# A decoder layer's last feed-forward part: tiles in pairs, W_up's product transposed

## The chip, the core and the metric

The kernel is one program on one core of a Trainium2 chip. The metric is the device time of one execution in microseconds. PE is TensorE, DVE is VectorE, ACT is ScalarE, POOL is GpSimd; SP issues most of the DMAs.

## What is computed

A decoder layer over 4 x 512 tokens of width 512, all in fp32. Three sublayers, each followed by x = layernorm(x + sublayer(x)):

```python
x = _layernorm(x + attn(x, w_qkv, b_qkv, w_o, b_o))         # 16 heads, causal
x = _layernorm(x + experts_by_token_id(x, ctx))             # g = silu(x C_e^T), u = x C_e^T, y = (g u) C_e^T
# third sublayer, the one that the change touches
logits = einsum('bsd,ed->bse', x, W_gate)                   # 8 gates
rw = softmax(top_k(logits, 2).values)
shared = einsum('bsd,od->bso', relu(einsum('bsd,od->bso', x, W_up)), W_down)
expert = einsum('bsd,do->bso', x, W_expert)
x = _layernorm(x + shared + rw.sum(-1, keepdims=True) * expert)
```

## The kernel before

Every large product is made in three matmuls of rounded fp32 (`three`, L544 to L546): each operand is split into a high and a low part, and high x high, high x low and low x high are summed in PSUM. So whatever is used as an operand is first rounded by ACT ("hi") and then its rest is taken by DVE ("lo"). D is 512, so a product over D has KT = 4 slices of 128, and a product of one tile of 128 tokens with a 512x512 matrix is 12 matmuls of 512 columns, or 24 of 256.

The order of work is written out by hand for each engine, with semaphores between them. The attention comes first. The last stage runs from about 470 us and has two parts. The first part runs over SORTED = 19 tiles of tokens sorted by expert: `z_part`, `gated`, `gu_transposes`, `y_part`, then `second_sum` and `second_scale` (sum and layer norm on DVE, with `second_root` on POOL), and a scatter of the rows to x2_rows in DRAM. Its loads (`load_x1`) go round four buffers in `rows`.

The second part, the one that is changed, runs over NTILE = 16 tiles. For each tile, `f_slot` on PE (L863) puts in this order: the first half of the product with W_expert and W_gate, 12 matmuls of 260 columns (`e_part`, bank C0); the transposes of the hidden rows (`hid_transposes`, L833, bank B1); the second half of the expert product (bank C1); the transposes of the next tile's x (`x2_transposes`, L825, bank B0); W_down's product (`d_part`, bank den); W_up's product of the next tile (`u_part`, bank A1). On the other engines, per tile:

- ACT: `tile_relu` (L1059, bank A1 to `hid` in SBUF), `g_tile_hi` (L1046, high part of the transposed hidden rows), `tile_gate` (two sigmoids, L1064 and L1065), `x_tile_hi` (L1042, high part of the transposed x of the next tile).
- DVE (`f_slot`, L1632): `third_sum` of the previous tile (add L1608, statistics L1610, L1612), `third_scale` (L1620), `gate_weight` (L1577 to L1581), `g_tile_lo` (L1543), `gated_expert` twice (L1590 to L1599), `x_tile_lo` (L1539).
- POOL: `third_root` (L1235, L1237), then `store`, an indirect DMA of the tile's rows (L1242). There is one output buffer: `third_scale` waits for the previous store to land.
- SP: `load_x2` (L523), two buffers in `probsB`, a load waits for the rows to be scattered and for its buffer.

At the seam, where the first part ends, PE has: `z_part` of tile 18, `x2_transposes` of tile 0, `y_part` of tile 17, `gu_transposes` of tile 18, `u_part` of tile 0, `y_part` of tile 18, then the first `f_slot`. DVE has there `second_sum` and `second_scale` of tiles 17 and 18 and then its first `f_slot`. Names such as `num`, `den`, `A`, `B`, `C` in the rows are PSUM banks; `arena` is the SBUF area that holds weights and all high and low parts; `rope` holds `hid`, `vv` the output buffer, `rden` the sum of the third sublayer, `rows` the ring of the first part.

Of the kernel before, what the change touches and what calls it, by code (L numbers as in the profile page):

```python
# [94 lines left out]
def decoder_layer(nc, x, itok, ctx, w_qkv, b_qkv, w_o, b_o, w_up, w_down, w_gate, w_expert, const, out):  # L95
# [7 lines left out]
    x2_2 = x2_rows.rearrange("(t q p) r -> t q p r", p=P, q=2)  # L103

    with ExitStack() as stack:
# [76 lines left out]
        gu, sq, silu, hid = rope[:, 0, 0, 0, :], rope[:, 0, 0, 1, :], rope[:, 0, 1, 0, :], rope[:, 0, 1, 1, :]  # L182
# [5 lines left out]
        x2_ring = [probsB_flat[:, k * (D + 1):(k + 1) * (D + 1)] for k in range(2)]  # L188
# [69 lines left out]
        x2_loaded = [sem(f"x2_loaded{k}") for k in range(2)]  # L258
        u_done, relu_done = sem("u_done"), sem("relu_done")
# [158 lines left out]
        def _(sp):  # L418
# [122 lines left out]
        def _(pe):  # L541
# [231 lines left out]
            z_bank, u_bank, y_bank, d_bank = ringA[0], ringA[1], num, den  # L773
# [932 lines left out]
```

## Time and profile before

| | us |
|---|---|
| median of 3 runs | 763.14 |
| the three runs | 758.93, 763.14, 763.40 |
| the profiled execution, own time | 757.67 |
| its span, first to last instruction | 755.9 |

| engine | busy us of the span | share |
|---|---|---|
| PE, matmuls | 692.1 | 92% |
| PE, weight loads | 532.1 | 70% |
| DVE | 476.4 | 63% |
| ACT | 284.7 | 38% |
| POOL | 251.9 | 33% |

The mean granted clock of PE over the span is 0.978 of full speed. Starts of matmuls are recorded; their ends are modelled, and a matmul row lasts longer than the step to the next one. So the pace of PE is read from the differences of starts. A row of weight loads (PEld) runs beside the matmuls.

### The profile page before, as it was taken

What the parts mean: (1) busy time and instruction counts of PE and PEld (TensorE: products, weight loads), DVE (VectorE), ACT (ScalarE), POOL (GpSimd) and SP (SyncE); (2) the same over time, 40 slices, a digit from 0 to 9 for tenths busy, and PEclk for the clock granted to TensorE, in tenths of its full rate; (3) what the DMA queues carried; (4) which work ended last, traced back from release to release, by engine and by line L of the source; (5) the groups of instructions that cost most, each with busy time, mean ns of one, the idle gap of its engine ahead of it and who ended that gap; (6) DMA issues with size and microseconds to landing.
All of it is one profiled execution on the core that took longest, in us unless ns stands there. A gap on an engine that the chain in (4) does not pass through costs nothing.

```text
span 755.9 us, 13990 instructions
## 1 busy us (share of the span) xinstructions
PE 692.1 (92%) x4272; PEld 532.1 (70%) x4273; DVE 476.4 (63%) x1300; ACT 284.7 (38%) x523; POOL 251.9 (33%) x301
## 2 busy tenths in 40 slices
PE   8689998998999999899998767899999999999994
PEld 7566665676755776576765446788888888888883
DVE  5978775667766566866678627466666655555553
ACT  4335544514644434555246514333333212222220
POOL 4824443335154324333351224032222321111111
PEclk9879999999999999999999999999999999999998
DMA  7492588305351313633055713032333011111110
GB/s 232 94 309 49 164 156 208 85 1 140 73 167 38 84 41 100 190 88 84 0 154 138 253 70 113 15 81 70 82 81 101 32 55 57 56 56 57 62 48 28
DMA packets 45545, 73.92 MB, mean 98 GB/s; under 512 B 12343, under 2 KB 14519, under 8 KB 45504
## 3 DMA queue, kind: packets, MB, share of 16 engines
q1 hardware_dynamic: 40512, 60.81, 30.8%
q0 software_dynamic: 4128, 12.64, 4.6%
q8 instruction: 16, 0.26, 0.1%
q10 hardware_dynamic: 864, 0.00, 0.1%
q14 instruction: 25, 0.20, 0.1%
HBM read 30.37 MB, written 18.68 MB: 65 GB/s over the span
## 4 chain that ended last, share of the span: by engine, by line
PE 73%; DVE 10%; issue 6%; POOL 4%; ACT 3%; DMA 2%; SPq 1%; POOLq 0%; DVEq 0%; ACTq 0%
PE A L544 11%; PE A L546 10%; PE A L545 10%; PE B L616 5%; PE num L655 5%; PE den L655 4%; PE C L640 4%; PE num L546 2%; PE num L544 2%; PE num L545 2%; PE den L544 2%; DMA arena<-rope 2%; PE den L546 2%; PE den L545 2%; PE C L546 2%
## 5 line engine op out<-in xcount | busy, mean ns | idle before, releaser
L544 PE MATMUL A<-arena 128*128 128x512 f32 (+2 forms) x460 | 172.6, 375 | 9.9 <-DVE arena L1327 4.1
L1293 DVE CUSTOM_DVE_ANT_0 B<-B,cst 128x128 f32<-128x128 f32 (+3 forms) x256 | 122.4, 509 | 79.0 <-PE B L616 75.8
L546 PE MATMUL A<-arena 128*128 128x512 f32 (+2 forms) x460 | 167.1, 363 | 0.0
L545 PE MATMUL A<-arena 128*128 128x512 f32 (+2 forms) x460 | 166.9, 363 | 0.0
L544 PEld LDWEIGHTS A<-arena 128*128 128x128 f32 x460 | 87.8, 191 | 29.5 <-issue 11.1
L616 PE MATMUL B<-arena 96*128 96x256 f32 (+2 forms) x256 | 80.7, 361 | 19.6 <-DVE mx L1293 10.1
L546 PEld LDWEIGHTS A<-arena 128*128 128x128 f32 x460 | 87.5, 190 | 13.9
L545 PEld LDWEIGHTS A<-arena 128*128 128x128 f32 x460 | 87.9, 191 | 11.2
L640 PE MATMUL C<-arena 128*128 128x256 f32 (+2 forms) x256 | 86.4, 355 | 4.1 <-ACT arena L925 1.6
L1113 POOL TENSOR_SCALAR_AFFINE_SELECT probsA<-probsA 128x512 f32<-128x512 f32 x32 | 20.4, 637 | 185.4 <-ACT probsA L941 129.0
L616 PEld LDWEIGHTS B<-arena 96*128 96x128 f32 x256 | 47.3, 195 | 40.0 <-DVE mx L1293 27.3
L640 PEld LDWEIGHTS C<-arena 128*128 128x128 f32 x256 | 46.7, 190 | 34.2 <-issue 20.4
L941 ACT ACTIVATE probsA<-C 128x512 f32<-128x512 f32 x64 | 38.4, 600 | 54.0 <-PE C L640 54.0
L941 ACT ACTIVATE probsB<-C 128x384 f32<-128x384 f32 x64 | 30.5, 495 | 46.1 <-PE C L640 46.1
L1104 POOL TENSOR_TENSOR rope<-rope,cst 128x512 f32<-128x512 f32 x32 | 41.0, 1280 | 12.5 <-DVE rope L1272 12.5
L1543 DVE TENSOR_TENSOR arena<-B,arena 128x512 fp32r<-128x512 f32 x35 | 24.2, 691 | 31.4 <-ACT arena L1046 31.4
L1046 ACT CAST arena<-B 128x512 fp32r<-128x512 f32 x35 | 20.6, 587 | 61.0 <-PE B L801 38.0
L1107 POOL TENSOR_TENSOR rope<-rope 128x512 f32<-128x512 f32 x32 | 41.9, 1309 | 4.7
L944 ACT ACTIVATE probsA<-C 128x512 f32<-128x512 f32 x32 | 19.2, 599 | 61.6 <-PE C L640 61.6
L1059 ACT ACTIVATE rope<-A 128x512 f32<-128x512 f32 x16 | 9.6, 597 | 76.3 <-PE A L546 76.3
L925 ACT CAST arena<-C 32x2048 fp32r<-32x2048 f32 x16 | 29.8, 1861 | 21.9 <-PE C L626 21.9
L544 PE MATMUL C<-arena 128*128 128x260 f32 x128 | 37.3, 292 | 0.0
(184 smaller groups left out, 1374.5 us busy)
## 6 DMA issues: line engine op xcount, KB each, us to landing
arena<-rope SPq DMA_DIRECT2D x192, 128.0 KB, 2.5
sorted_rows<-ybuf SPq DMA_DIRECT2D x20, 256.0 KB, 4.4
rows<-sorted_rows SPq DMA_DIRECT2D x19, 257.0 KB, 3.1
probsB<-x_rows SPq DMA_DIRECT2D x16, 256.5 KB, 2.6
rows<-in_x_dram SPq DMA_DIRECT2D x4, 1024.0 KB, 7.7
x_in<-in_x_dram SPq DMA_DIRECT2D x3, 1024.0 KB, 8.7
x_in<-in_ctx_dram SPq DMA_DIRECT2D x2, 1024.0 KB, 8.1
rope<-in_ctx_dram SPq DMA_DIRECT2D x2, 1024.0 KB, 8.2
```

Of the source, the lines that this page charges most:

```text
L544: pe.matmul(o, l_hi, r_hi, start=first, stop=False)
L545: pe.matmul(o, l_hi, r_lo, start=False, stop=False)
L546: return pe.matmul(o, l_lo, r_hi, start=False, stop=last)
L616: mm = pe.matmul(ringB[m % 2][:, i * 2 * P:i * 2 * P + w], qstack[g % 2][0:AUXROW, h, qt * P:(qt + 1) * P], kstack[g % 2][0:AUXROW, h, 0:w ...
L640: mm = pe.matmul(ringC[nC_odd(nC_score, s, g, j)][:, at:at + w], kstack[g % 2][:, h, kt * P:(kt + 1) * P], qstack[g % 2][:, h, S - w:S], s ...
L655: mm = pe.matmul(o[h * HD:(h + 1) * HD, kt * P:S], lhs, probs[:, h, 0:w], start=(kt == 0), stop=(kt == TT - 1))
L925: act.copy(qstack[g % 2][AUXROW:P, :, :], src).then_inc(c_read, 1)
L941: act.activation(probs[:, h, 0:w], scores[:, off:off + w], ACT.Exp, scale=SCALE).then_inc(c_read, 1)
L1104: pool.tensor_tensor(b, b, cos_t, ALU.mult).then_inc(rope_cos, 1)
L1107: pool.tensor_tensor(a, a, b, ALU.add).then_inc(rope_sum, 1)
L1293: a = dve.tensor_tensor_reduce(scores, scores, mask[:, S - w:S], 1.0, -3.0e38, ALU.add, ALU.max, mx[:, qt, h:h + 1])
L1543: dve.tensor_tensor(lo, ringB[1][:].rearrange("p (k t) -> p k t", k=KT), hi.bitcast(F32), ALU.subtract).then_inc(gt_read, 1)
```

## The change

The second part of the last stage goes over pairs of tiles. `u_pair` computes W_up's product transposed: W_up's slices are the stationary operand and x of both tiles (256 columns) the moving one, so the hidden rows come out as they are needed for W_down, in banks A0 and A1, two of the four slices in each. The relu on ACT then rounds straight from PSUM into the high part (`pair_relu`), and DVE takes the rest of max(u, 0) (`relu_lo`); the hidden transposes and the cast after them are gone. x's transposes alternate between banks B0 and B1; both halves of the expert product stand together; W_down's product alternates between banks den and num. x2's loads go round four buffers, the two further ones in `rows`. At the seam, the first tile's expert product and the second tile's transposes stand ahead of the first part's last `y_part`, and the second tile's rest on DVE stands ahead of `second_sum` of the last tile. The hidden parts lie where x1's and gu's parts were.

Left out below: new semaphores, the number of buffers in `number(t, 2)` and `place_in(t, 2)` (now 4) in `gate_weight`, `gated_expert`, `third_sum` and `third_scale`, and renamed views.

```diff
-x2T_hi, x2T_lo = carve(KT, P), carve(KT, P)
-hT_hi, hT_lo = carve(KT, P), carve(KT, P)
+x2T_hi, x2T_lo = carve(KT, 2 * P), carve(KT, 2 * P)
 assert place[0] == phase3_stacks
+place[0] -= 8 * KT * P
+hT_hi, hT_lo = carve(KT, 2 * P), carve(KT, 2 * P)
+place[0] = phase3_stacks
 up_hi, up_lo = carve(KT, D), carve(KT, D)
...
-x2_ring = [probsB_flat[:, k * (D + 1):(k + 1) * (D + 1)] for k in range(2)]
+x2_ring = [probsB_flat[:, k * (D + 1):(k + 1) * (D + 1)] for k in range(2)] + [rows[:, k, 0:D + 1] for k in range(2)]
...
     def load_x2(t):
-        j, k = number(t, 2), place_in(t, 2)
-        if later(j - 1):
-            hold(sp, sp_passed, e_read, j - 1)
+        j, k = number(t, 4), place_in(t, 4)
+        if later(j - 3):
+            hold(sp, sp_passed, e_read, j - 3)
+        elif j >= 2:
+            hold(sp, sp_passed, x1_free, SORTED - 4 + j)
         hold(sp, sp_passed, x2_scattered, 16 * (j + E))
-        src = x2_v[j, :, :] if isinstance(j, int) else x2_2[bass.ds(t[0], 1), t[1], :, :].rearrange("o p r -> (o p) r")
+        src = x2_v[j, :, :] if isinstance(j, int) else x2_4[bass.ds(t[0], 1), t[1], :, :].rearrange("o p r -> (o p) r")
         sp.dma_start(x2_ring[k], src).then_inc(x2_loaded[k], 16)
     for i in range(4):
...
             load_x1((r, m))
     for i in range(SORTED - 3, SORTED):
         load_x1((0, i))
-    for j in range(2):
+    for j in range(4):
         load_x2((0, j))
-    with sp.Fori(1, NTILE // 2) as r:
-        for m in range(2):
+    with sp.Fori(1, NTILE // 4) as r:
+        for m in range(4):
             load_x2((r, m))
     sp.wait_ge(out_stored, 16 * NTILE)
...
         times(y_bank[:], guT_hi, guT_lo, selected(e)).then_inc(y_done, 1)
     def x2_transposes(t):
-        j, k = number(t, 2), place_in(t, 2)
-        pe.wait_ge(x2_loaded[k], 16 * turn(t, 2) + 16)
-        pe.wait_ge(xt_read, SORTED + j)
+        j, k, half = number(t, 4), place_in(t, 4), t[1] % 2
+        pe.wait_ge(x2_loaded[k], 16 * turn(t, 4) + 16)
+        if later(j - 1):
+            pe.wait_ge(x2t_read, j - 1)
+        elif j == 0:
+            pe.wait_ge(xt_read, SORTED)
+        else:
+            pe.wait_ge(gt_read, SORTED)
         for k4 in range(KT):
-            mm = pe.transpose(ringB[0][:, k4 * P:(k4 + 1) * P], x2_ring[k][:, k4 * P:(k4 + 1) * P], ident)
-        mm.then_inc(xt_done, 1)
-
-    def hid_transposes(t):
-        j = number(t, 2)
-        pe.wait_ge(relu_done, j + 1)
-        pe.wait_ge(gt_read, SORTED + j)
-        for k in range(KT):
-            mm = pe.transpose(ringB[1][:, k * P:(k + 1) * P], hid[:, k * P:(k + 1) * P], ident)
-        mm.then_inc(gt_done, 1)
-
-    def u_part(t):
-        j = number(t, 2)
-        pe.wait_ge(xt_read, SORTED + j + 1)
+            mm = pe.transpose(ringB[half][:, k4 * P:(k4 + 1) * P], x2_ring[k][:, k4 * P:(k4 + 1) * P], ident)
+        mm.then_inc(x2t_done, 1)
+    def tile_of(both, half):
+        return both[:, :, half * P:(half + 1) * P]
+    def u_pair(t):
+        j = number(t, 4)
+        pe.wait_ge(x2t_read, j + 2)
         if later(j):
-            pe.wait_ge(relu_done, j)
-        times(u_bank[:], x2T_hi, x2T_lo, lambda k: (up_hi[:, k, :], up_lo[:, k, :])).then_inc(u_done, 1)
-
-    def e_part(t, half):
-        j = number(t, 2)
-        if half == 0 and later(j):
+            pe.wait_ge(h_read, j)
+        else:
+            pe.wait_ge(z_read, SORTED)
+        for m in range(KT):
+            for k in range(KT):
+                mm = three(ringA[m // 2][:, m % 2 * 2 * P:(m % 2 + 1) * 2 * P], up_hi[:, k, m * P:(m + 1) * P],
+                           up_lo[:, k, m * P:(m + 1) * P], x2T_hi[:, k, :], x2T_lo[:, k, :], k == 0, k == KT - 1)
+            if m % 2 == 1:
+                mm.then_inc(u_done, 1)
+    def e_part(t):
+        j, half = number(t, 4), t[1] % 2
+        pe.wait_ge(x2t_read, j + 1)
+        if later(j):
             pe.wait_ge(e_read, j)
-        times(ringC[half][:, 0:EH], x2T_hi, x2T_lo,
-              lambda k: (we_hi[:, k, half, :], we_lo[:, k, half, :])).then_inc(e_done, 1)
+        for part in range(2):
+            times(ringC[part][:, 0:EH], tile_of(x2T_hi, half), tile_of(x2T_lo, half),
+                  lambda k: (we_hi[:, k, part, :], we_lo[:, k, part, :])).then_inc(e_done, 1)
     def d_part(t):
-        j = number(t, 2)
-        pe.wait_ge(gt_read, SORTED + j + 1)
-        if later(j):
-            pe.wait_ge(d_read, j)
-        times(d_bank[:], hT_hi, hT_lo, lambda k: (down_hi[:, k, :], down_lo[:, k, :])).then_inc(d_done, 1)
+        j, half = number(t, 4), t[1] % 2
+        pe.wait_ge(h_read, j - half + 2)
+        if later(j - 1):
+            pe.wait_ge(d_read, j - 1)
+        elif j == 1:
+            pe.wait_ge(y_read, SORTED)
+        times(d_banks[half][:], tile_of(hT_hi, half), tile_of(hT_lo, half),
+              lambda k: (down_hi[:, k, :], down_lo[:, k, :])).then_inc(d_done, 1)
     def x_slot(r, m):
         z_part((r, m))
...
         y_part((r, m - 1))
         gu_transposes((r, m))
-    def f_slot(r, m):
-        e_part((r, m), 0)
-        hid_transposes((r, m))
-        e_part((r, m), 1)
-        x2_transposes((r, m + 1))
-        d_part((r, m))
-        u_part((r, m + 1))
+    def f_pair(r, m, more=True):
+        u_pair((r, m))
+        for i in range(2):
+            e_part((r, m + i))
+            if more:
+                x2_transposes((r, m + i + 2))
+            d_part((r, m + i))
     pe.wait_ge(a_read, DVE_LOOP + DVE_BATCH * (NB - 1) + 2 + EARLY + TT)
     pe.wait_ge(prep_lo, LATE)
...
     x2_transposes((0, 0))
     y_part((0, SORTED - 2))
     gu_transposes((0, SORTED - 1))
-    u_part((0, 0))
+    pe.wait_ge(we_lo_set, 3)
+    e_part((0, 0))
+    x2_transposes((0, 1))
     y_part((0, SORTED - 1))
-    pe.wait_ge(we_lo_set, 3)
-    f_slot(0, 0)
-    with pe.Fori(0, NTILE // 2 - 1) as r:
-        for m in range(1, 3):
-            f_slot(r, m)
-    last = (0, NTILE - 1)
-    e_part(last, 0)
-    hid_transposes(last)
-    e_part(last, 1)
-    d_part(last)
+    u_pair((0, 0))
+    e_part((0, 1))
+    for i in range(2):
+        x2_transposes((0, 2 + i))
+    for i in range(2):
+        d_part((0, i))
+    f_pair(0, 2)
+    with pe.Fori(1, NTILE // 4 - 1) as r:
+        for m in (0, 2):
+            f_pair(r, m)
+    f_pair(0, NTILE - 4)
+    f_pair(0, NTILE - 2, False)
...
         act.activation(silu, ringA[0][:], ACT.Sigmoid).then_inc(sig_done, 1)
         act.activation(sq, ringA[0][:], ACT.Square).then_inc(z_read, 1)
-    def tile_relu(t):
-        act.wait_ge(u_done, number(t, 2) + 1)
-        act.activation(hid, ringA[1][:], ACT.Relu).then_inc(relu_done, 1)
+    def x2_tile_hi(t):
+        half = t[1] % 2
+        act.wait_ge(x2t_done, number(t, 4) + 1)
+        act.copy(x2T_hi[:, :, half * P:(half + 1) * P],
+                 ringB[half][:].rearrange("p (k t) -> p k t", k=KT)).then_inc(x2t_hi, 1)
+    def pair_relu(t):
+        for i in range(2):
+            act.wait_ge(u_done, number(t, 4) + i + 1)
+            act.activation(hT_hi[:, 2 * i:2 * i + 2, :], ringA[i][:].rearrange("p (m t) -> p m t", m=2), ACT.Relu).then_inc(h_hi, 1)
     def tile_gate(t):
-        act.wait_ge(gate_step, 4 * number(t, 2) + 3)
+        act.wait_ge(gate_step, 4 * number(t, 4) + 3)
         act.activation(rw[:, 0:1], gap[:], ACT.Sigmoid)
         act.activation(rw[:, 1:2], gap[:], ACT.Sigmoid, scale=-1.0).then_inc(gate_sig, 1)
...
         x_tile_hi(number((r, m), 4) + 1, x1T_hi)
         g_tile_hi(number((r, m), 4), guT_hi)
-    def f_slot(r, m):
-        n = SORTED + number((r, m), 2)
-        tile_relu((r, m))
-        g_tile_hi(n, hT_hi)
-        tile_gate((r, m))
-        x_tile_hi(n + 1, x2T_hi)
+    def f_pair(r, m, more=True):
+        pair_relu((r, m))
+        for i in range(2):
+            tile_gate((r, m + i))
+            if more:
+                x2_tile_hi((r, m + i + 2))
     x_tile_hi(0, x1T_hi)
     x_slot(0, 0)
...
             x_slot(r, m)
     x_slot(0, SORTED - 2)
     z_out((0, SORTED - 1))
-    x_tile_hi(SORTED, x2T_hi)
+    x2_tile_hi((0, 0))
     g_tile_hi(SORTED - 1, guT_hi)
-    f_slot(0, 0)
-    with act.Fori(0, NTILE // 2 - 1) as r:
-        for m in range(1, 3):
-            f_slot(r, m)
-    last = (0, NTILE - 1)
-    tile_relu(last)
-    g_tile_hi(SORTED + NTILE - 1, hT_hi)
-    tile_gate(last)
+    tile_gate((0, 0))
+    x2_tile_hi((0, 1))
+    pair_relu((0, 0))
+    for i in range(2):
+        x2_tile_hi((0, 2 + i))
+    tile_gate((0, 1))
+    f_pair(0, 2)
+    with act.Fori(1, NTILE // 4 - 1) as r:
+        for m in (0, 2):
+            f_pair(r, m)
+    f_pair(0, NTILE - 4)
+    f_pair(0, NTILE - 2, False)
...
         dve.wait_ge(ln2_rstd, i + 1)
         dve.tensor_scalar(x2_out[k][:, 0:D], ybuf[:], mv[:, 0:1], rstd[:], ALU.subtract, ALU.mult).then_inc(x2_ready, 1)
+    def x2_tile_lo(t):
+        half = t[1] % 2
+        dve.wait_ge(x2t_hi, number(t, 4) + 1)
+        dve.tensor_tensor(x2T_lo[:, :, half * P:(half + 1) * P], ringB[half][:].rearrange("p (k t) -> p k t", k=KT),
+                          x2T_hi[:, :, half * P:(half + 1) * P].bitcast(F32), ALU.subtract).then_inc(x2t_read, 1)
+    def relu_lo(t, i):
+        dve.wait_ge(h_hi, number(t, 4) + i + 1)
+        dve.scalar_tensor_tensor(hT_lo[:, 2 * i:2 * i + 2, :], ringA[i][:].rearrange("p (m t) -> p m t", m=2), 0.0,
+                                 hT_hi[:, 2 * i:2 * i + 2, :].bitcast(F32), ALU.max, ALU.subtract).then_inc(h_read, 1)
     def gate_weight(t):
-        j = number(t, 2)
+        j = number(t, 4)
         dve.wait_ge(e_done, 2 * j + 1)
         dve.tensor_copy(lg[:], ringC[0][:, 0:GATES]).then_inc(gate_step, 1)
...
             second_sum((r, m - 1))
-    def f_slot(r, m, first):
-        n = SORTED + number((r, m), 2)
-        if not first:
-            third_sum((r, m - 1))
-            third_scale((r, m - 1))
-        gate_weight((r, m))
-        g_tile_lo(n, hT_hi, hT_lo)
-        gated_expert((r, m), 0)
-        gated_expert((r, m), 1)
-        x_tile_lo(n + 1, x2T_hi, x2T_lo)
+    def gated_experts(t):
+        for half in range(2):
+            gated_expert(t, half)
+    def f_pair(r, m, more=True):
+        a, b = (r, m), (r, m + 1)
+        third_sum((r, m - 1))
+        relu_lo(a, 0)
+        third_scale((r, m - 1))
+        relu_lo(a, 1)
+        gate_weight(a)
+        gated_experts(a)
+        if more:
+            x2_tile_lo((r, m + 2))
+        third_sum(a)
+        gate_weight(b)
+        third_scale(a)
+        gated_experts(b)
+        if more:
+            x2_tile_lo((r, m + 3))
     x_tile_lo(0, x1T_hi, x1T_lo)
     for i in range(4):
...
     for i in range(SORTED - 3, SORTED - 1):
         x_slot(0, i, True)
     gated((0, SORTED - 1))
-    x_tile_lo(SORTED, x2T_hi, x2T_lo)
+    x2_tile_lo((0, 0))
     second_scale((0, SORTED - 3))
     g_tile_lo(SORTED - 1, guT_hi, guT_lo)
     second_sum((0, SORTED - 2))
     second_scale((0, SORTED - 2))
+    gate_weight((0, 0))
+    gated_experts((0, 0))
+    x2_tile_lo((0, 1))
     second_sum((0, SORTED - 1))
     second_scale((0, SORTED - 1))
-    f_slot(0, 0, True)
-    f_slot(0, 1, False)
-    with dve.Fori(1, NTILE // 2 - 1) as r:
-        for m in range(2):
-            f_slot(r, m, False)
-    f_slot(0, NTILE - 2, False)
-    last = (0, NTILE - 1)
-    third_sum((0, NTILE - 2))
-    third_scale((0, NTILE - 2))
-    gate_weight(last)
-    g_tile_lo(SORTED + NTILE - 1, hT_hi, hT_lo)
-    gated_expert(last, 0)
-    gated_expert(last, 1)
-    third_sum(last)
-    third_scale(last)
+    for i in range(2):
+        relu_lo((0, 0), i)
+    for i in range(2):
```

## Rows read from the trace of the kernel before

**Rows 1.** The page, busy us of engines, share of span, instructions.
```profile
PE 692.1 (92%) x4272; PEld 532.1 (70%) x4273; DVE 476.4 (63%) x1300; ACT 284.7 (38%) x523; POOL 251.9 (33%) x301
```

**Rows 2.** Windows, columns us, PE, PEld, DVE, ACT, POOL busy, clock, DMA share, GB/s.
```profile
594.00:612.00 18.00, 17.07 (x100) 14.87 (x99) 9.66 (x27) 3.14 (x7) 5.62 (x9) 1.00 0.11 33
612.00:741.00 129.00, 129.00 (x784) 115.41 (x783) 69.44 (x182) 27.54 (x70) 26.27 (x42) 1.00 0.17 55
```

**Rows 3.** Timeline of PE, one tile: start us, duration, engine, line, operation.
```profile
660.12 0.48 PE L544 MATMUL den<-arena 128*128 128x512 f32 x1
...
662.96 0.39 PE L544 MATMUL A<-arena 128*128 128x512 f32 x1
...
665.67 0.28 PE L544 MATMUL C<-arena 128*128 128x260 f32 x1
...
666.98 0.28 PE L546 MATMUL C<-arena 128*128 128x260 f32 x1
667.11 0.60 PE L833 MATMUL B<-cst,rope 128*128 128x128 f32 x4
667.46 0.37 PE L544 MATMUL C<-arena 128*128 128x260 f32 x1
...
668.99 0.60 PE L825 MATMUL B<-cst,probsB 128*128 128x128 f32 x4
669.34 0.47 PE L544 MATMUL den<-arena 128*128 128x512 f32 x1
```

**Rows 4.** Timeline of PE at the seam of the two parts.
```profile
594.29 0.48 PE L544 MATMUL A<-arena 128*128 128x512 f32 x1
...
603.17 0.60 PE L825 MATMUL B<-cst,probsB 128*128 128x128 f32 x4
604.70 0.50 PE L544 MATMUL den<-arena 128*128 128x512 f32 x1 [0.93 <-DVE arena L1543]
```

**Rows 5.** Timeline of PE in the attention, twelve matmuls of 256 columns.
```profile
168.60 0.28 PE L544 MATMUL A<-arena 128*128 128x256 f32 x1
...
169.91 0.28 PE L546 MATMUL A<-arena 128*128 128x256 f32 x1
```

**Rows 6.** Groups by form, weight loads: busy us, mean ns, idle before.
```profile
L545 PEld LDWEIGHTS C<-arena 128*128 128x128 f32 x128 | 24.1, 188 | 0.6
```

**Rows 7.** Timeline of DVE, the same tile.
```profile
663.15 0.69 DVE L1608 TENSOR_TENSOR rden<-rden,den 128x512 f32<-128x512 f32 x1 [1.44 <-PE den L546]
...
664.72 0.18 DVE L1612 BATCH_NORM_AGGREGATE mv<-stat 128x2 f32<-128x6 f32 x1 [0.15 <-DVE stat L1610]
666.12 0.55 DVE L1620 TENSOR_SCALAR vv<-rden,mv,rstd 128x512 f32<-128x512 f32 x1 [1.21 <-POOL rstd L1237]
667.30 0.17 DVE L1577 COPY lg<-C 128x8 f32<-128x8 f32 x1 [0.64 <-PE C L546]
...
667.83 0.16 DVE L1581 TENSOR_TENSOR gap<-top 128x1 f32<-128x1 f32 x1
...
669.15 0.88 DVE L1599 SCALAR_TENSOR_TENSOR rden<-C,gate,probsB 128x252 f32<-128x252 f32 x2
670.24 0.69 DVE L1539 TENSOR_TENSOR arena<-B,arena 128x512 fp32r<-128x512 f32 x1 [0.21 <-ACT arena L1042]
```

**Rows 8.** Timeline of ACT, the same tile.
```profile
669.62 0.59 ACT L1042 CAST arena<-B 128x512 fp32r<-128x512 f32 x1 [1.10 <-PE B L825]
```

**Rows 9.** DMA issues from 605 us on: count, median us to landing.
```profile
out_dram<-vv,id_ring POOLq DMA_INDIRECT x16, 2.8
```

**Rows 10.** Timeline of POOL, the same tile.
```profile
667.55 1.08 POOL L1242 DMA_INDIRECT out_dram<-vv,id_ring  x1 [1.57 <-DVE vv L1620]
```

**Rows 11.** Timeline of DVE at the seam.
```profile
598.65 0.55 DVE L1571 TENSOR_SCALAR vv<-ybuf,mv,rstd 128x512 f32<-128x512 f32 x1 [1.11 <-POOL rstd L1220]
...
602.92 0.55 DVE L1571 TENSOR_SCALAR vv<-ybuf,mv,rstd 128x512 f32<-128x512 f32 x1 [1.12 <-POOL rstd L1220]
603.38 0.16 DVE L1577 COPY lg<-C 128x8 f32<-128x8 f32 x1
```

More of the change, by code:

```diff
@@ L102, in decoder_layer @@
     sorted_4 = sorted_rows[0:SORTED // 4 * 4 * P, :].rearrange("(t q p) r -> t q p r", p=P, q=4)
-    x2_2 = x2_rows.rearrange("(t q p) r -> t q p r", p=P, q=2)
+    x2_4 = x2_rows.rearrange("(t q p) r -> t q p r", p=P, q=4)
     with ExitStack() as stack:
@@ L180, in decoder_layer @@
         sort = sb("sort", [P, 24, NTILE])
-        gu, sq, silu, hid = rope[:, 0, 0, 0, :], rope[:, 0, 0, 1, :], rope[:, 0, 1, 0, :], rope[:, 0, 1, 1, :]
+        gu, sq, silu = rope[:, 0, 0, 0, :], rope[:, 0, 0, 1, :], rope[:, 0, 1, 0, :]
         x1_ring = [rows[:, k, 0:D + 2] for k in range(4)]
@@ L257, in decoder_layer @@
         x2_ready, x2_scattered = sem("x2_ready"), sem("x2_scattered")
-        x2_loaded = [sem(f"x2_loaded{k}") for k in range(2)]
-        u_done, relu_done = sem("u_done"), sem("relu_done")
+        x2_loaded = [sem(f"x2_loaded{k}") for k in range(4)]
+        x2t_done, x2t_hi, x2t_read = sem("x2t_done"), sem("x2t_hi"), sem("x2t_read")
+        u_done, h_hi, h_read = sem("u_done"), sem("h_hi"), sem("h_read")
         e_done, e_read, d_done, d_read = sem("e_done"), sem("e_read"), sem("d_done"), sem("d_read")
@@ L771, in _ @@
             mm.then_inc(gates_done, 1)
-            z_bank, u_bank, y_bank, d_bank = ringA[0], ringA[1], num, den
+            z_bank, y_bank, d_banks = ringA[0], num, (den, num)
             def expert_of(t):
@@ L1583, in gated_expert @@
             def gated_expert(t, half):
-                j, k = number(t, 2), place_in(t, 2)
+                j, k = number(t, 4), place_in(t, 4)
                 if half == 0:
@@ L1592, in gated_expert @@
                         dve.wait_ge(out_stored, 16 * (j - 1))
-                    dve.tensor_copy(id_ring[:, k:k + 1], x2_ring[k][:, D:D + 1])
+                    dve.tensor_copy(id_ring[:, k % 2:k % 2 + 1], x2_ring[k][:, D:D + 1])
                     dve.wait_ge(gate_step, 4 * j + 4)
@@ L1603, in third_sum @@
             def third_sum(t):
-                j = number(t, 2)
+                j = number(t, 4)
                 dve.wait_ge(d_done, j + 1)
                 dve.wait_ge(e_read, j + 1)
-                dve.tensor_tensor(acc, acc, den[:], ALU.add).then_inc(d_read, 1)
+                dve.tensor_tensor(acc, acc, (num if t[1] % 2 else den)[:], ALU.add).then_inc(d_read, 1)
                 dve.wait_ge(d_read, j + 1)
@@ L1614, in third_scale @@
             def third_scale(t):
-                j = number(t, 2)
+                j = number(t, 4)
                 dve.wait_ge(ln3_rstd, j + 1)
@@ L1658, in _ @@
             second_scale((0, SORTED - 2))
+            gate_weight((0, 0))
+            gated_experts((0, 0))
+            x2_tile_lo((0, 1))
             second_sum((0, SORTED - 1))
             second_scale((0, SORTED - 1))
-            f_slot(0, 0, True)
-            f_slot(0, 1, False)
-            with dve.Fori(1, NTILE // 2 - 1) as r:
-                for m in range(2):
-                    f_slot(r, m, False)
-            f_slot(0, NTILE - 2, False)
-            last = (0, NTILE - 1)
-            third_sum((0, NTILE - 2))
-            third_scale((0, NTILE - 2))
-            gate_weight(last)
-            g_tile_lo(SORTED + NTILE - 1, hT_hi, hT_lo)
-            gated_expert(last, 0)
-            gated_expert(last, 1)
-            third_sum(last)
-            third_scale(last)
+            for i in range(2):
+                relu_lo((0, 0), i)
+            for i in range(2):
+                x2_tile_lo((0, 2 + i))
+            third_sum((0, 0))
+            gate_weight((0, 1))
+            third_scale((0, 0))
+            gated_experts((0, 1))
+            f_pair(0, 2)
+            with dve.Fori(1, NTILE // 4 - 1) as r:
+                for m in (0, 2):
+                    f_pair(r, m)
+            f_pair(0, NTILE - 4)
+            f_pair(0, NTILE - 2, False)
+            third_sum((0, NTILE - 1))
+            third_scale((0, NTILE - 1))
 _INS = ['x', 'itok_BxS_13_99985', 'ctx_2048', 'L0_attn_w_qkv', 'L0_attn_b_qkv', 'L0_attn_w_o', 'L0_attn_b_o',
```

## The prediction

> **What bounds the kernel now.** I read the page's busy line first, then the windows of the last stage, then the timeline of one tile of it, engine by engine, and at last the seam between the two parts of the stage. The page says that PE is busy for 92% of the span [rows 1]. The windows say more: from 612 to 741 us, where fourteen tiles of the second part run, PE is busy for 129.00 of 129.00 us at a granted clock of 1.00, that is, at its 2.4 GHz level, with DVE at 69.44 us, ACT at 27.54 and POOL at 26.27 [rows 2]. So this part is a row of matmuls without a hole. What the change is worth there is what it takes out of PE's own stream, less any hole it opens.
>
> One tile, read from the timeline of PE by start times [rows 3] (ends are modelled, so I use only differences of starts): W_down's product 660.12 to 662.96, 2.84 us; W_up's product of the next tile 662.96 to 665.67, 2.71; first half of the expert product 665.67 to 667.11, 1.44; four transposes of the hidden rows 0.35 to 667.46; second half 1.53; four transposes of the next tile's x 0.35, to 669.34. Sum 9.22 (660.12 to 669.34). The second half is the same twelve matmuls as the first, and 0.09 longer: its first matmul follows transposes and starts late. I count that to them, so four transposes cost 0.35 + 0.09 = 0.44 us.
>
> The one hole is at the seam. After x's transposes at 603.17 the next product could start at 603.17 + 0.35 = 603.52; it starts at 604.70 [rows 4]. 1.18 us are lost, waiting for the hidden tile's low part, which stood on DVE behind the layer norm of the first part's last tile. The clock stayed at 1.00 over this hole (window 594 to 612) [rows 2].
>
> **The change, part by part.**
>
> *Hidden transposes removed.* W_up's product now comes out transposed, so 16 groups of four transposes go. All lie on PE's stream: 16 x 0.44 = -7.0 us. With them goes one 512-column cast on ACT per tile; ACT idles most of this part, worth nothing. DVE keeps one 512-wide pass per tile (relu_lo for g_tile_lo): nothing.
>
> *W_up's product in another shape.* Before: 12 matmuls of 512 columns per tile, 24 per pair, 2 x 2.71 = 5.42 us. After: 48 per pair with 256 columns each. The columns are as many (12,288), the instructions twice as many. The kernel already has that form, the V projection: twelve matmuls of 128x256, eleven steps in 169.91 - 168.60 = 1.31 us, 0.119 us each [rows 5], the same as the 260-column ones of the expert product, (666.98 - 665.67)/11 = 0.119 [rows 3]. So 48 x 0.119 = 5.72 us, +0.30 per pair, +2.4 us for eight. Bounds: 0 if the time went by columns alone (5.42). Above: a weight load is shown as 188 ns [rows 6]; were the 24 additional loads of a pair all in the open, that is 24 x 0.188 = 4.5 us per pair. I take 0.119, which is the very shape.
>
> A rule speaks against the edit here. The Trainium skill, "TensorE: Matmul & The Clock Gate", section "Measured speedup vs the span model", says that a weight load overlaps matmuls in flight only if it goes to another row group; all of these use all rows. By its section "LDWEIGHTS", 128 columns take 128/1.2 = 107 ns, so the 24 further loads would add 2.6 us to each pair, an estimate, and the sum would come to -7.0 + 8 x 2.6 + 0.3 = +14 us, some 777 us. The trace does not agree: with a load ahead of each 256-column matmul the step is 0.119 us [rows 5], too short for the two in turn by the page's own figures.
>
> *The steady pair, is there a new hole?* New waits: W_up's product of a pair waits for x of both tiles and for the previous pair's hidden low parts; W_down's waits for both hidden halves. I set the start of W_up's product to 0 and lay PE out without holes: W_up 0 to 5.72; experts a to 8.59 (24 x 0.119 + 0.01); x transposes to 8.94; W_down a, 2.84, to 11.78; experts b to 14.64; transposes to 14.99; W_down b to 17.83. By difference: 2 x 9.22 - 0.88 + 0.30 = 17.86. Then DVE, in its new order, with durations and releases from [rows 7]. There a PE product is seen by DVE 0.19 after PE has gone on (662.96 to 663.15), the sum chain takes 1.57 to its last step (664.72), the scaling can start 1.40 after that (666.12, POOL's root between), the gate chain takes 0.53 to the gap (667.30 to 667.83).
>
> - Hidden low a, half of W_up done at 2.86: ACT from 3.05, 0.59 long; DVE 3.7 to 4.3. Ahead of it stands third_sum of the previous tile, 0.2 to 1.9.
> - Hidden low b: W_up done at 5.72, ACT 5.9 to 6.5, DVE 6.5 to 7.2. Wanted by W_down a at 8.94: 1.7 us to spare, covered by experts a.
> - Gate a from 5.72 + 1.43 + 0.19 = 7.3, gap at 7.9, sigmoids by 8.4, the two gated sums 0.88, the second not before 8.59 + 0.19: done by 9.3. Wanted by experts b at 11.78: 2.4 to spare.
> - x low of the next a: transposed 8.94, ACT 0.28 later [rows 8], DVE 9.9 to 10.6.
> - third_sum a from 11.78 + 0.19 = 11.97, last step 13.54. Gate b after it, 13.7, gap 14.2. third_scale a at 13.54 + 1.40 = 14.94, 0.55 long. Only behind it gated experts b: gate 15.5, sums 15.7 to 16.6. Then x low of the next b, 16.6 to 17.3.
>
> That last one is wanted by the next W_up product at 17.83: 0.5 us to spare. It is the narrow place of the new order. Before, third_sum and third_scale of a tile did not stand between: x's rest was done at 670.24 + 0.69 = 670.93 [rows 7], and its W_up product came at 669.34 + 2.84 = 672.18, with 1.25 us to spare and the same W_down product as its cover. I cost the reordering at 0, covered by W_down b (2.84 us) and by little else.
>
> *Moved DMAs.* On SP's queue x2's loads now go round four buffers and wait for a tile two further back: earlier, not later. The two that borrow x1's buffers wait for second_sum of the first part's tiles 16 and 17, which stand on DVE ahead of 598.65, and are read at about 610.5: over ten us. Stores, on POOL's queue: one takes 2.8 us from issue to landing [rows 9], and third_scale waits for the last. third_scale a ends at 15.5; POOL issues 0.88 after that (666.12 + 0.55 [rows 7] to 667.55 [rows 10]), so at 16.4, and even with its 1.08 of issue in full it has landed by 16.4 + 1.1 + 2.8 = 20.3; third_scale b is due in the next pair, at 17.83 + 4.3 = 22.1. Nothing.
>
> *The seam.* To 594.29 all is as before. Then, instead of W_up: experts 0 (0.09 + 2.86) to 597.24, x transposes of tile 1 to 597.59, the first part's last product 2.84 to 600.43. W_up of the pair needs x low of tile 1. On DVE that stands behind second_scale of tile 17 at 598.65, the gate chain and the gated sums of tile 0. From the rows of the seam [rows 11] a gate copy follows a second_scale by 0.46 (602.92, 603.38): 599.11. Gap 599.64. From gap to gated sums is 1.32 in the steady tile [rows 7], of which one 512-wide pass (0.69, as that at 670.24) is hidden low work that here isn't in between, leaving 0.63: 600.27. The sums 0.88, x low 0.69: 601.84, and PE goes just behind, at 601.9. Hole 1.5 us for 1.18: +0.3. Bounds: no hole at all on one side, -1.2; the unshortened 1.32 on the other, a hole of 2.2, +1.0. What stands behind: second_sum and second_scale of tile 18 come after x low of tile 1 now, ready by 605.3, and x2's last scatter a few us later; its reader is the load of tile 15, far off.
>
> *Sum.* -7.0 + 2.4 + 0.3 = -4.3 us. The profiled execution took 757.67 us (span 755.9 and 1.8 around it), so 753.4 in such an execution. The median of the three runs shown is 763.14, 5.5 above that; the difference of the stage doesn't depend on it, so 763.14 - 4.3 = 758.8 us.
>
> **Rivals.**
>
> *The narrow place closes* (ends slower). If x low of the second tile comes later than I walked it by more than 0.5 us, PE stands at each W_up product. The pair is 0.58 shorter than before, so from 0.5 + 0.58 = 1.1 us late on, the kernel is slower than before. For it: five things in a row on DVE, two of them released by other engines. Against: each is a measured row, and DVE is busy only 54% of this part. At 1.1 late it gives 763; at 2 us late, 7 x 1.5 = 10.5, less the 4.3: 769.3.
>
> *A dear small matmul*: the doubled weight loads stand in the open, between the matmuls. By the 188 ns row, 8 x 4.5 = 36 on top of -7.0 + 0.3: about 792 us. Against it stand rows 5.
>
> *A cheap one.* Time by columns alone and the hole no larger than now: -7.0, 756.1. Against it rows 5 again; for it, only that those matmuls ran between attention's other work.
>
> *The seam grows* to a hole of 2.2 or more: -3.6, 759.5. It can't turn the sign.
>
> **How the numbers follow.** Forecast with its seam variants (-3 to -6) 0.66; narrow place partly closed, gain of 3 to loss of 7: 0.17; beyond that 0.04; small matmul dear 0.02; cheap, or something more gained, 0.11. The prediction is 758.8. The runs of before themselves lie from 758.93 to 763.4, so a median may sit 4 us lower for no reason of the change: low end 753.5. The high end, 763.5, takes in a gain wholly lost to the narrow place. About 1%, 7.6 us, is what a measurement of this kernel can tell from no change. -4.3 is 0.56%: within 1% in most cases. Faster by over 1% takes the cheap matmul or a shift of the median: 0.14. Slower by over 1% takes a stall of (7.6 + 4.3)/7 = 1.7 us in each pair, or dear loads: 0.06.
>
> **What would show it.** Right: no L833 transposes; W_up's 48 matmuls 0.119 apart, 5.7 us; pairs 17.9 us apart; PE without holes from the second pair on; a hole of about 1.5 us before the first W_up product, ended by DVE. Wrong: an idle time before each W_up product released by DVE's x low part (the narrow place); steps over 0.12 us in it (loads); a granted clock under 1.00 behind the seam, which I took to be unchanged.

## The result and the profile after

The changed kernel takes 758.47 us (median) beside 763.18 us for the kernel before. The ratio is 0.994, with a 95% interval of 0.9911 to 0.9969, a gain of 2.4 to 6.8 us. So it is faster by 0.6%, less than the 1% below which I had counted it as no change. The forecast was 758.8 us, no change by that bound.

A single execution of either kernel scatters by more than that, so the gain is to be read where it arises. The page of the changed kernel, its span and the busy line that answers to [rows 1]:

```profile
span 752.8 us, 14078 instructions
...
PE 690.9 (92%) x4400; PEld 536.7 (71%) x4401; DVE 477.1 (63%) x1300; ACT 276.7 (37%) x507; POOL 252.1 (33%) x301
```

PE has 128 more matmuls (4400 for 4272): 192 more in W_up's products, less 64 transposes. ACT has 16 instructions fewer. The spans differ by 755.9 - 752.8 = 3.1 us, but attention, which no edit touches, was 1.5 us slower in this execution (the last stage begins at 472.12 us for 470.65). To take it out I read from a mark that both kernels have, the first part's last transposes of gated rows (`gu_transposes` of tile 18; the expectations call them its last hidden transposes), to the last matmul. Timeline of PE of the changed kernel, start us and duration first:

```profile
595.41 0.60 PE L806 MATMUL B<-cst,rope 128*128 128x128 f32 x4
...
599.08 0.48 PE L549 MATMUL num<-arena 128*128 x1
...
601.68 0.39 PE L551 MATMUL num<-arena 128*128 x1
603.35 0.38 PE L549 MATMUL A<-arena 128*128 128x256 f32 x1 [1.28 <-DVE arena L1609]
603.57 0.28 PE L550 MATMUL A<-arena 128*128 128x256 f32 x1
...
609.20 0.28 PE L549 MATMUL C<-arena 128*128 128x260 f32 x1
...
618.43 0.28 PE L549 MATMUL A<-arena 128*128 128x256 f32 x1
...
636.30 0.28 PE L549 MATMUL A<-arena 128*128 128x256 f32 x1
...
742.42 0.39 PE L551 MATMUL num<-arena 128*128 128x512 f32 x1
```

The mark is at 595.41, the last matmul starts at 742.42: 147.01 us. The same two in the kernel before:

```profile
593.94 0.60 PE L801 MATMUL B<-cst,rope 128*128 128x128 f32 x4
...
745.59 0.39 PE L546 MATMUL den<-arena 128*128 128x512 f32 x1
```

That is 151.65 us. The stretch is 4.64 us shorter. This stretch is the yardstick of the experiments below.

The windows that answer to [rows 2] (us, busy of PE, PEld, DVE, ACT, POOL, clock, DMA share, GB/s):

```profile
594.00:616.00 22.00, 20.72 (x145) 19.01 (x144) 10.90 (x29) 3.63 (x8) 4.83 (x7) 1.00 0.16 44
616.00:736.00 120.00, 120.00 (x860) 113.36 (x859) 67.40 (x180) 19.57 (x54) 26.27 (x42) 1.00 0.18 55
```

PE is again busy without a hole behind the seam, at clock 1.00. It is the same bound as before with less in it. DVE of the changed kernel, at the seam and at one narrow place, answers to [rows 7] and [rows 11]:

```profile
600.13 0.55 DVE L1604 TENSOR_SCALAR vv<-ybuf,mv,rstd 128x512 f32<-128x512 f32 x1 [1.12 <-POOL rstd L1253]
...
601.82 0.88 DVE L1643 SCALAR_TENSOR_TENSOR rden<-C,gate,probsB 128x252 f32<-128x252 f32 x2
602.61 0.68 DVE L1609 TENSOR_TENSOR arena<-B,arena 128x512 fp32r<-128x512 f32 x1
...
624.82 0.55 DVE L1664 TENSOR_SCALAR vv<-rden,mv,rstd 128x512 f32<-128x512 f32 x1 [1.89 <-DMA out_dram<-vv,id_ring]
...
652.94 0.68 DVE L1609 TENSOR_TENSOR arena<-B,arena 128x512 fp32r<-128x512 f32 x1
```

```profile
654.18 0.28 PE L549 MATMUL A<-arena 128*128 128x256 f32 x1
```

At the seam the second tile's low part ends at 603.29 and PE goes at 603.35. At the narrow place it ends at 652.94 + 0.68 = 653.62, and the next W_up product starts at 654.18, so 0.56 are to spare, or 0.5 if the 0.06 from DVE's end to PE's start at the seam is taken off. That holds for four of the six such places; at the first and the last (636.30 and 725.69) it is 0.1 more.

### The profile page after: what moved, and what is told of

It is laid out like the page before. It is cut to its first block, busy times and chain, and to the rows that moved or that the text cites. A ratio compares the mean times of both kernels' runs of the same rounds, so it can differ in the third digit from the quotient of the medians.

```text
span 752.8 us, 14078 instructions
## 1 busy us (share of the span) xinstructions
PE 690.9 (92%) x4400; PEld 536.7 (71%) x4401; DVE 477.1 (63%) x1300; ACT 276.7 (37%) x507; POOL 252.1 (33%) x301
## 4 chain that ended last, share of the span: by engine, by line
PE 71%; DVE 11%; issue 6%; POOL 4%; ACT 3%; DMA 3%; SPq 1%; POOLq 0%; DVEq 0%; ACTq 0%
PE A L549 11%; PE A L551 10%; PE A L550 10%; PE B L621 5%; PE num L660 5%; PE den L660 4%; PE C L645 4%; PE num L551 3%; PE num L549 3%; PE num L550 3%; DMA arena<-rope 2%; PE C L551 2%; PE C L550 2%; PE C L549 2%; DVE B L1326 2%
## 5 line engine op out<-in xcount | busy, mean ns | idle before, releaser
L549 PE MATMUL A<-arena 128*128 128x256 f32 (+2 forms) x524 | 184.6, 352 | 11.7 <-DVE arena L1360 4.1
L551 PE MATMUL A<-arena 128*128 128x256 f32 (+2 forms) x524 | 178.9, 341 | 0.0
L550 PE MATMUL A<-arena 128*128 128x256 f32 (+2 forms) x524 | 178.8, 341 | 0.0
L549 PEld LDWEIGHTS A<-arena 128*128 128x128 f32 x524 | 101.1, 193 | 30.2 <-issue 10.7
L551 PEld LDWEIGHTS A<-arena 128*128 128x128 f32 x524 | 100.6, 192 | 11.4
L550 PEld LDWEIGHTS A<-arena 128*128 128x128 f32 x524 | 101.1, 193 | 9.0
L549 PE MATMUL num<-arena 128*128 (+1 forms) x108 | 44.4, 411 | 0.0
L551 PE MATMUL num<-arena 128*128 (+1 forms) x108 | 42.5, 393 | 0.0
L550 PE MATMUL num<-arena 128*128 (+1 forms) x108 | 42.2, 391 | 0.0
## 6 DMA issues: line engine op xcount, KB each, us to landing
probsB<-x_rows SPq DMA_DIRECT2D x8, 256.5 KB, 3.2
rows<-x_rows SPq DMA_DIRECT2D x8, 256.5 KB, 3.2
```

Of the source, the lines that this page charges most:

```text
L549: pe.matmul(o, l_hi, r_hi, start=first, stop=False)
L550: pe.matmul(o, l_hi, r_lo, start=False, stop=False)
L551: return pe.matmul(o, l_lo, r_hi, start=False, stop=last)
```

## The experiments

**1. Doubled small matmuls alone.** On the kernel before:

```diff
-times(u_bank[:], x2T_hi, x2T_lo, lambda k: (up_hi[:, k, :], up_lo[:, k, :])).then_inc(u_done, 1)
+for c in range(2):
+    cols = slice(c * 2 * P, (c + 1) * 2 * P)
+    mm = times(u_bank[:, cols], x2T_hi, x2T_lo, lambda k: (up_hi[:, k, cols], up_lo[:, k, cols]))
+mm.then_inc(u_done, 1)
```

> The kernel before, with one edit: W_up's product of each tile is made of 24 matmuls of 256 columns in place of 12 of 512; the transposes of the hidden rows stay, the result is the same. It prices the doubled instructions and weight loads by themselves. My theory (a step of 0.119 us for 256 columns, 0.226 for 512): 24 x 0.119 - 2.71 = +0.15 us per tile, the tile's period 9.23 to 9.38, the last stage 2.4 us longer than before. Rival, time goes by columns alone: 0. Rival, weight loads in the open (188 ns each): 12 x 0.188 = +2.3 us per tile, +36 in all.

Timeline of PE, hidden transposes of two tiles in a row, and the start of a W_up product between them:

```profile
666.23 0.60 PE L833 MATMUL B<-cst,rope 128*128 128x128 f32 x4
...
671.30 0.28 PE L544 MATMUL A<-arena 128*128 128x256 f32 x1
671.42 0.28 PE L545 MATMUL A<-arena 128*128 128x256 f32 x1
...
675.61 0.60 PE L833 MATMUL B<-cst,rope 128*128 128x128 f32 x4
```

The period is 9.38 us, as expected, and the stretch from the mark (601.21) to the last matmul (755.34) is 154.13 us, 2.48 longer than before; 2.4 were expected. Both rivals fall: it isn't free, and the loads aren't in the open. By whole runs the ratio is 1.0091 (1.0044 to 1.0138), that is, at least 3.4 us, somewhat more than the 2.5 of the stretch (1.0033). In the profiled execution attention took 5.7 us longer than before's. The changed kernel, run again without an edit (experiment 7), began its last stage 4.6 us later than in its first profile, so most of a difference of that size needs no cause in the edit. Why the whole runs show more than the stretch stays open.

**2. Hidden transposes away, nothing else.** On the kernel before, the two calls of `hid_transposes` go, and the high and low parts are taken from `hid`. What this kernel computes is no longer the layer, as W_down's operand isn't transposed:

```diff
-    hid_transposes((r, m))
...
-    g_tile_hi(n, hT_hi)
+    hid_hi(number((r, m), 2))     # waits for relu_done, copies hid to hT_hi
...
-    g_tile_lo(n, hT_hi, hT_lo)
+    hid_lo(n)                     # hid - hT_hi to hT_lo
```

> The kernel before without the sixteen groups of hidden transposes: ACT and DVE take W_down's operand from the untransposed hidden rows in SBUF, so what W_down gets is not transposed (that part of the computation is changed); all products, loads and sums stay. It prices the removal alone. My theory (0.44 us of PE per group): period 9.23 to 8.79, the last stage 16 x 0.44 = 7.0 us shorter, less 0.4 because the first tile still waits at the seam until DVE is done: 6.6 shorter. Rival, the first matmul after the transposes isn't late by their doing: 16 x 0.35 = 5.6, less 0.4: 5.2 shorter. Rival, a new wait for the high and low part takes the place: less than 4 shorter, with idle time ahead of W_down's product.

```profile
605.27 0.60 PE L825 MATMUL B<-cst,probsB 128*128 128x128 f32 x4
607.24 0.50 PE L544 MATMUL den<-arena 128*128 128x512 f32 x1 [1.38 <-DVE arena L1549]
615.69 0.60 PE L825 MATMUL B<-cst,probsB 128*128 128x128 f32 x4
624.49 0.60 PE L825 MATMUL B<-cst,probsB 128*128 128x128 f32 x4
```

The period is 8.80 us (615.69 to 624.49) for 9.23, and the stretch (596.48 to 741.43) 144.95 us, 6.70 shorter; 6.6 were expected. At the seam PE comes earlier by the transposes and waits longer by them: from 605.27 + 0.35 to 607.24 are 1.62 us for 1.18. So the 0.09 that I had counted to the transposes is theirs: without it the sum would have been 5.2. The four whole runs, from 753.51 to 771.33 us, scatter too much to say anything.

Experiments 1 and 2 are the two large terms: -6.70 and +2.48.

**3 and 4. Load on the narrow place.** On the changed kernel, in `f_pair` on DVE, one or three passes:

```diff
 gated_experts(b)
 if more:
+    for n in range(1):                       # 3 in the other
+        dve.tensor_tensor(spare[n], sin_t, cos_t, ALU.add)
     x2_tile_lo((r, m + 3))
```

> The changed kernel with one more DVE pass of 512 columns (0.61 us, sum of two constants into unused memory) ahead of x's low part of the second tile of each pair, six times. It loads the narrow place by less than its slack. In the profile of the changed kernel that low part is done about 0.65 us ahead of W_up's product. My theory: the slack swallows it, 0 to 0.1 us per pair, the stage longer by under 0.6 us. Rival, the place is already binding (hidden stalls, or a release later than the row's end): 0.6 per pair, +3.6.

> The same with three more passes (1.83 us), beyond the slack. My theory: PE stands 1.83 - 0.65 = 1.2 us ahead of each of six W_up products, the wait released by DVE's x low part, so the stage is 7 us longer than the changed kernel's and about 2.5 longer than before's. Rival, there is other room (a later product catches up, or the low part isn't what W_up waits for last): under 3 us longer.

With one pass, DVE and then PE:

```profile
658.95 0.68 DVE L1696 TENSOR_TENSOR rope<-cst 128x512 f32<-128x512 f32 x1
659.55 0.69 DVE L1609 TENSOR_TENSOR arena<-B,arena 128x512 fp32r<-128x512 f32 x1
```

```profile
659.97 0.39 PE L551 MATMUL num<-arena 128*128 128x512 f32 x1
660.29 0.39 PE L549 MATMUL A<-arena 128*128 128x256 f32 x1
660.51 0.28 PE L550 MATMUL A<-arena 128*128 128x256 f32 x1
```

With three:

```profile
675.15 0.69 DVE L1609 TENSOR_TENSOR arena<-B,arena 128x512 fp32r<-128x512 f32 x1
```

```profile
674.38 0.39 PE L551 MATMUL num<-arena 128*128 128x512 f32 x1
675.89 0.39 PE L549 MATMUL A<-arena 128*128 128x256 f32 x1 [1.12 <-DVE arena L1609]
```

One pass of 0.60 lengthened the stretch (601.34 to 749.28) by 0.93 us to 147.94. In the pair shown, the product starts 0.32 after the last matmul for 0.23, so it is 0.09 late; that is so in four of the six pairs, and in the first and the last nothing is late. But in all six the first step is some 0.1 too long (here 0.22 for 0.12), as the low part is ready only just in time: 4 x 0.09 + 6 x 0.1 = 0.96. The expectation of under 0.6 missed. I had put the slack at 0.65, which only the first and the last pair have, where 0.60 - 0.09 = 0.51 is what the other four show; and, the larger part, I had left out the first steps.

With three passes (1.80) the stretch (595.33 to 750.47) is 155.14, 8.13 longer; 7 were expected. The waits are released by DVE's low part. In the pair shown the product starts 675.89 - 674.38 = 1.51 after the last matmul for 0.23, so it waits 1.28, and 1.80 - 1.28 is again a slack of 0.5. Four waits of 1.3, two of 1.2 and six first steps of 0.1 are 8.2. Both experiments measure the slack that the prediction had walked out. The rival that the place binds already falls, as 3.6 would have been lost with one pass. By whole runs the second is slower than the kernel before, ratio 1.0139 (1.0066 to 1.0212); for the first there are too few to give a ratio.

**5. The seam's order undone.** On the changed kernel:

```diff
 # PE
+y_part((0, SORTED - 1))
 pe.wait_ge(we_lo_set, 3)
 e_part((0, 0))
 x2_transposes((0, 1))
-y_part((0, SORTED - 1))
 u_pair((0, 0))
 # DVE
+second_sum((0, SORTED - 1))
+second_scale((0, SORTED - 1))
 gate_weight((0, 0))
 gated_experts((0, 0))
 x2_tile_lo((0, 1))
-second_sum((0, SORTED - 1))
-second_scale((0, SORTED - 1))
```

> The changed kernel with its order at the seam undone: on PE the first part's last product goes ahead of the first tile's expert product and the second tile's transposes, and on DVE second_sum and second_scale of the last tile go ahead of the first gate chain and of x's low part of the second tile. The pairs stay. It tells what the order at the seam is worth apart from the pairs. My theory, walked from rows of the changed kernel (last hidden-part transposes of the first part at 595.41, second_sum of tile 17 over at 597.95): the last product starts at 598.0, ends 600.85, experts to 603.7; DVE sums tile 18 from 601.05, scales it at 603.9, gate, gated sums and low part until 607.1; W_up's first product at 607.1 where it now is at 603.35: 3.8 us longer, two holes on PE in place of one. Rival, the work of the seam only changes places: within 1 us of the changed kernel.

Timeline of PE, then windows of the same kernel:

```profile
595.98 0.60 PE L806 MATMUL B<-cst,rope 128*128 128x128 f32 x4
598.77 0.51 PE L549 MATMUL num<-arena 128*128 x1 [2.19 <-DVE ybuf L1590]
...
600.36 0.63 PE L550 MATMUL num<-arena 128*128 x1
600.78 0.63 PE L551 MATMUL num<-arena 128*128 x1
...
603.21 0.28 PE L549 MATMUL C<-arena 128*128 128x260 f32 x1
...
606.08 0.60 PE L835 MATMUL B<-cst,probsB 128*128 128x128 f32 x4
609.48 0.58 PE L549 MATMUL A<-arena 128*128 128x256 f32 x1 [2.81 <-DVE arena L1609]
...
611.36 0.41 PE L551 MATMUL A<-arena 128*128 128x256 f32 x1
611.57 0.41 PE L549 MATMUL A<-arena 128*128 128x256 f32 x1
...
616.76 0.28 PE L549 MATMUL C<-arena 128*128 128x260 f32 x1
```

```profile
600.00:604.00 4.00, 4.00 (x17) 3.31 (x16) 1.14 (x2) 0.00 (x0) 1.66 (x3) 0.68 0.26 81
...
611.00:613.00 2.00, 2.00 (x12) 2.00 (x12) 0.00 (x0) 0.00 (x0) 0.00 (x0) 0.56 0.13 47
```

The stretch is 154.01 us (595.98 to 749.99), 7.0 longer, where I had expected 3.8. The two holes are about as walked (2.2 and 3.0): 598.77 - 596.33 = 2.44 and 609.48 - 606.43 = 3.05, together 4.05 more than the changed kernel's one of 1.44. The rest is the clock. Behind each hole PE runs at its lower level for a while: steps of 0.42 (600.36 to 600.78) for 0.23 with 512 columns, 0.21 (611.36 to 611.57) for 0.12 with 256, granted clock 0.68 and 0.56 in those windows. The last product takes 603.21 - 598.77 = 4.44 for 2.83, W_up's 616.76 - 609.48 = 7.28 for 5.85: +1.61 and +1.43. 4.05 + 1.61 + 1.43 = 7.1. That a hole would cost clock I had left out of the expectation. By whole runs the ratio is 1.0033 (1.0003 to 1.0063): with the pairs but without the seam's order the kernel isn't faster than before.

**6. A better seam.** In the changed kernel the hole of 1.44 us is a wait for a low part that stands behind work nobody on PE wants soon. Its high part on ACT and its low part on DVE go ahead of the first gate chain:

```diff
 # DVE                        # ACT
+x2_tile_lo((0, 1))           +x2_tile_hi((0, 1))
 gate_weight((0, 0))           tile_gate((0, 0))
 gated_experts((0, 0))
-x2_tile_lo((0, 1))           -x2_tile_hi((0, 1))
```

> The changed kernel with one more move at the seam: x's high and low part of the second tile go ahead of the first tile's gate and gated sums on ACT and DVE. The result is the same. In the changed kernel PE stands from 601.91 to 603.35 for that low part, which is behind 2.0 us of gate chain and gated sums. My theory: the low part is done at about 601.3, before the last product ends at 601.91; the hole of 1.44 us is gone, with the late first step of 0.1: 1.5 us shorter than the changed kernel, and no new wait, as the expert product of tile 1 needs the gated sums only 5.7 us later. Rival, another wait ends last there (W_up's product waits for bank A or the previous hidden parts): a hole stays, under 0.5 gained. By whole runs 1.5 us is 0.2%, at the edge of what they can tell; the profile decides.

```profile
601.42 0.68 DVE L1609 TENSOR_TENSOR arena<-B,arena 128x512 fp32r<-128x512 f32 x1
```

```profile
596.24 0.60 PE L806 MATMUL B<-cst,rope 128*128 128x128 f32 x4
599.55 0.60 PE L835 MATMUL B<-cst,probsB 128*128 128x128 f32 x4
602.74 0.28 PE L549 MATMUL A<-arena 128*128 128x256 f32 x1
```

The low part is done at 602.10 and W_up's product follows its predecessor without a hole. The stretch is 145.47 us (596.24 to 741.71), 1.54 shorter than the changed kernel's: the hole of 1.44 and the late first step of 0.1. Median 756.99 us, ratio to the kernel before 0.9922 (0.9893 to 0.9952), which overlaps with the changed kernel's.

**7 and 8. Both once more, on one chip.** The changed kernel as it is, and that of experiment 6.

> The changed kernel unchanged, beside the next one on one chip. My theory: attention, which no edit touches, differs from execution to execution by several us (the last stage began between 470.0 and 476.5 us in the profiles so far), so whole runs scatter more than the change is worth, while the stretch from the first part's last hidden transposes to the last matmul is again 147.0 us within 0.2. Rival, the stretch itself scatters by a us or more: then the gain of 4.6 us read from one profile of each kernel would be luck in part.

> The version with x's rest of the second tile ahead of the first gate chain, on the same chip as the changed kernel. My theory: the same stretch is 145.5 us within 0.2, 1.5 below the changed kernel's, and the ratio to before lies 0.002 lower than that of the changed kernel, with intervals that overlap. Rival, the 1.5 us come back later (a wait of the second pair): the stretch above 146.5.

The stretches are 147.01 us (600.06 to 747.07) and 145.47 us (600.31 to 745.78), to the last digit those of the first profiles. Whole runs: 758.41 us, ratio 0.9922 (0.9887 to 0.9958), and 758.28 us, ratio 0.9932 (0.9899 to 0.9965). So the 1.5 us of the better seam are shown in the profiles and not by whole runs: the ratio was expected 0.002 lower and came 0.001 higher, with intervals that overlap almost whole. That is no contradiction, for the time ahead of the mark scatters by more. The last stage began between 469.56 us (experiment 5) and 476.75 us (experiment 7) in the profiles, all with the same code ahead of it, and from there to the mark it took between 123.29 us (both first profiles) and 127.64 us (experiment 8), at a granted clock between 1.00 and 0.74 from 470 to 490 us.

## Why the prediction was right, point by point

- *PE's stream is the bound, and stays it.* Right: 120.00 busy us of 120.00 behind the seam.
- *Transposes -7.0.* Right: -6.70 in experiment 2, with the seam's growth of 1.62 - 1.18 = 0.44 in it, so -7.14 by themselves.
- *Small matmuls +2.4.* Right: +2.48 in experiment 1. W_up's starts in the changed kernel lie 17.87 us apart (618.43, 636.30) for 17.86 forecast. The shown load of 188 ns [rows 6] is longer than this step, so it can't stand in the open between the matmuls. The Trainium skill, "TensorE: Matmul & The Clock Gate", says in its section "The mechanism" (the prediction named the section behind it) that a weight load overlaps matmuls in flight only in another row group. With the 107 ns a load of its section "LDWEIGHTS (loading the stationary operand)" that made this term some +20 us, an estimate. With all rows in use, the step of 0.12 us in experiment 1 contradicts the rule for this kernel.
- *Seam +0.3.* Right: a hole of 603.35 - 601.91 = 1.44 for 1.47 forecast, 1.18 before. Walked from the mark, W_up's first start was forecast 7.96 us behind it (601.9 - 593.94) and came 7.94 behind it.
- *The reordering in the pairs costs nothing, with 0.5 us to spare.* Right, and the narrow place is where it was said to be (experiments 3 and 4). The walk left out the 0.1 that a late start costs. The rival of its closing is priced with seven W_up products; the runs show six, as the second pair's low parts are done 3.8 us ahead of its product.
- *Moved DMAs: nothing.* PE lost nothing by them, but the walk behind it missed. It counted on stores that land 2.8 us after their issue, as all sixteen did before, and on earlier loads of x2 that disturb nothing. In the changed kernel a load of x2 is issued 0.7 us behind the store of a pair's first tile, where before it came 670.40 - 667.55 = 2.85 behind:

```profile
620.21 1.09 POOL L1275 DMA_INDIRECT out_dram<-vv,id_ring  x1 [1.48 <-DVE vv L1664]
```

```profile
620.89 0.34 SPq L528 DMA_DIRECT2D probsB<-x_rows  x1
```

The six stores with such a load beside them took 4.4 to 4.7 us to land; the other ten, the first tiles' of the last two pairs among them, which have no load, took 2.8. That the load is the cause is likely, but no run tested it. In the steady pair there was still room: the store issued at 634.73 had landed by 639.3, and third_scale came at 640.61. In the first pair there was none. It has its two W_down products back to back, so its two stores come closer together than in the steady pair, the only one that I had walked. The store of 620.21 landed at about 624.7, and third_scale of the second tile, due at about 622.18 + 1.40 = 623.6, waited for it until 624.82 (the 1.89 in its row, shown with the result, counts from the end of DVE's work before it). It cost PE nothing: the hidden low part behind it was done at 625.97 and wanted at 618.43 + 8.94 = 627.37. With 1.4 us more it would have been a stall.
- *Sum.* -4.3 forecast, -4.64 measured in the stretch. Of the 0.3 left over, 0.26 is a wait of the last tile in the kernel before that the sum didn't hold. Its timeline, PE and then DVE:

```profile
742.71 0.28 PE L546 MATMUL C<-arena 128*128 128x260 f32 x1
742.95 0.50 PE L544 MATMUL den<-arena 128*128 128x512 f32 x1
743.28 0.39 PE L545 MATMUL den<-arena 128*128 128x512 f32 x1
```

```profile
742.20 0.69 DVE L1543 TENSOR_TENSOR arena<-B,arena 128x512 fp32r<-128x512 f32 x1 [0.38 <-ACT arena L1046]
```

W_down had no transposes of a next tile ahead of it to cover the hidden low part, which is done at 742.89. So there is a step of 0.24 for 0.12, and the product takes 745.59 - 742.95 = 2.64 from its first start to its last, for 2.50 in the changed kernel's last one (739.92 to 742.42). With it the terms add up: -7.14 + 2.48 + 0.26 (the seam's hole, 1.44 for 1.18) - 0.26 = -4.66.

That the median came within 0.4 us of the forecast is in part luck: it rests on a median of before that scatters by more.

## What to carry to other kernels

Where one engine is busy without a hole, an edit is worth what it takes out of that engine's stream, priced by differences of starts, with the late first step behind an interruption counted to it; look elsewhere in the same kernel for the very shape that the new form will use. Then walk the other engines' queues through the new order once for the steady state and once for each seam, note the slack of every wait, and move to the front whatever the bound engine waits for. When a gain is smaller than the scatter of whole runs, compare a stretch between two marks that both kernels have and that lies behind the noisy part.

## What I had not expected of the hardware

- A hole on PE can cost more than its length. Holes of 1.18, 1.44 and 1.62 us (before, changed, experiment 2) left the granted clock at 1.00. Holes of 2.44 and 3.05 us in experiment 5 were followed by matmuls at the lower level, 1.2 GHz, at steps of 0.42 for 0.23 and 0.21 for 0.12 us, and cost 1.6 and 1.4 us over and above their own length. In that experiment this clock loss was 3.0 of 7.0 us.
- At the lower level 256 columns took 0.21 us a step, and 512 took 0.42, in proportion to the columns; at 2.4 GHz they took 0.119 to 0.120 and 0.226 to 0.231, which isn't quite in proportion. That excess of small matmuls is the +2.4 us of this change.
- The stretch from the mark to the last matmul repeats to 0.01 us between executions and chips (147.01 twice, 145.47 twice), while what lies ahead of the mark varies by several us, the first part of the last stage too (123.29 to 127.64 us).
- A store to DRAM that otherwise landed in 2.8 us took 4.4 to 4.7 us where a load of 256.5 KB was issued 0.7 us behind it.
